# One transposed maximum row per head chunk, indicators built on GpSimd, a new order of score units, and a second output stored in halves, in a four-branch cross attention

**Profiler page.** The page is one execution under the profiler, slowest core; times in us unless marked ns, Lnnn a source line. Parts: engine busy times, 40 slices in busy tenths (PEclk is TensorE's granted clock), DMA queues, the critical chain, the costliest instruction groups (busy, mean ns, idle before and its releaser), DMA issues.

```text
span 46.5 us, 1393 instructions; the slowest of 8 cores (45.5 to 46.5 us)
## 1 busy us (share of the span) xinstructions
PE 40.9 (88%) x570; PEld 30.8 (66%) x570; DVE 29.4 (63%) x73; ACT 22.1 (48%) x49; POOL 15.4 (33%) x35
## 2 busy tenths in 40 slices
PE   0999999999999979999499998998999699999600
PEld 0999986689999958395178757533889585466100
DVE  1986057468809797299982999976896891000700
ACT  0820190079950022791064758994986966204000
POOL 4992000600199930009559200000019970000000
PEclk9999999999999999999999999999999999999999
DMA  0499799999999999999999852100000000000052
GB/s 0 77 341 240 117 266 291 287 282 295 391 357 322 330 290 321 282 374 337 338 254 247 176 164 70 38 0 0 0 0 14 0 0 0 0 0 0 7 190 91
DMA packets 3254, 7.90 MB, mean 170 GB/s; under 512 B 368, under 2 KB 1392, under 8 KB 3248
## 3 DMA queue, kind: packets, MB, share of 16 engines
q1 hardware_dynamic: 3168, 7.67, 55.8%
q10 hardware_dynamic: 80, 0.15, 1.0%
HBM read 7.49 MB, written 0.33 MB: 168 GB/s over the span
## 4 chain that ended last, share of the span: by engine, by line
DMA 32%; PE 18%; issue 18%; SPq 14%; ACT 6%; POOL 3%; DVE 2%; POOLq 1%
DMA wvs<-in_wvs 32%; PE ps L502 6%; PE ps L388 4%; SPq L306 3%; SPq L303 3%; SPq L304 3%; SPq L308 3%; PE ps L456 2%; ACT pT L705 2%; PE ps L481 2%; ACT s L629 2%; PE ps L341 2%; PE ps L499 2%; POOL p L922 2%; POOL p L918 1%
## 5 line engine op out<-in xcount | busy, mean ns | idle before, releaser
L910 POOL TENSOR_TENSOR s<-s,m_g 128x616 f32<-128x616 f32 (+1 forms) x4 | 3.9, 992 | 5.2 <-DVE m_g L734 5.2
L328 PE MATMUL ps<-xq,wq 128*128 128x256 f32 (+1 forms) x18 | 5.4, 448 | 0.0
L508 PE MATMUL ps<-zeros 128*128 128x64 bf16 x76 | 4.2, 242 | 1.1 <-DVE zeros L767 1.1
L508 PEld LDWEIGHTS ps<-zeros 128*128 128x128 bf16 x76 | 4.1, 131 | 1.1 <-DVE zeros L767 1.1
L328 PEld LDWEIGHTS ps<-xq,wq 128*128 128x128 f32 (+1 forms) x18 | 3.8, 227 | 1.2 <-issue 0.7
L634 ACT ACTIVATE pT<-ps 128x1024 f32<-128x1024 f32 x4 | 3.9, 1021 | 0.5 <-PE ps L442 0.5
L760 DVE TENSOR_TENSOR res<-ps,xb 128x320 f32<-128x320 f32 x2 | 1.0, 492 | 4.7 <-PE ps L502 4.7
L918 POOL TENSOR_TENSOR p<-p_small,z_g 128x32 f32<-128x32 f32 x2 | 1.0, 512 | 8.9 <-DVE z_g L859 8.9
L356 PE MATMUL ps<-cc,wkh 128*128 128x154 f32 (+1 forms) x24 | 3.5, 296 | 0.0
L356 PEld LDWEIGHTS ps<-cc,wkh 128*128 128x128 f32 (+1 forms) x24 | 3.1, 172 | 0.1
L734 DVE TENSOR_REDUCE m_g<-s 128x8 f32<-128x616 f32 (+1 forms) x4 | 2.4, 641 | 1.2 <-ACT s L623 1.2
(11 more groups left out here) (104 smaller groups left out, 88.1 us busy)
## 6 DMA issues: line engine op xcount, KB each, us to landing
wks<-in_wks SPq DMA_DIRECT2D x2, 640.0 KB, 9.6
wvs<-in_wvs SPq DMA_DIRECT2D x2, 640.0 KB, 13.8
wv<-in_wv SPq DMA_DIRECT2D x2, 640.0 KB, 17.1
wk<-in_wk SPq DMA_DIRECT2D x4, 256.0 KB, 8.1
xq<-in_xq SPq DMA_DIRECT2D x2, 288.0 KB, 3.9
cc<-in_cc SPq DMA_DIRECT2D x1, 512.0 KB, 6.7
wo<-in_wo SPq DMA_DIRECT2D x2, 160.0 KB
xn<-in_xn SPq DMA_DIRECT2D x1, 320.0 KB, 15.8
```

Source lines behind the costliest of these rows:

```text
L328: mm = nc.tensor.matmul(turned_at(c), wq[rows, k, c * 128:(c + 1) * 128], xq[k][:, 0:T2], start=(k == 0), stop=(k == 1))
L508: nc.tensor.matmul(ps[:, 7, 0:WARM], zeros[:, :], zeros[:, 0:WARM], start=True, stop=True)
L910: nc.gpsimd.tensor_tensor(of_group(s_1[:, n, :, :], g), of_group(s_1[:, n, :, :], g), over_keys(m_g, n + 2, g), ALU.add).then_inc(s_sub[n], 1)
```

**Starting point.**

| | us |
|---|---|
| median of 3 runs | 48.09 (47.97 to 48.24) |
| the profiled execution's own time | 48.25 |
| its span (slowest core of 8; cores 45.5 to 46.5) | 46.5 |
| PE busy | 40.9 (88%) |
| PE weight load busy | 30.8 (66%) |
| DVE busy | 29.4 (63%) |
| ACT busy | 22.1 (48%) |
| POOL busy | 15.4 (33%) |
| DMA | 7.90 MB, mean 170 GB/s |

**Task.**

```python
def _sdpa(q, k, v):
    s = jnp.einsum('bhqd,bhkd->bhqk', q, k) / np.sqrt(HD)
    return jnp.einsum('bhqk,bhkd->bhqd', jax.nn.softmax(s, axis=-1), v)

# x (16, 128, 320), context (16, 128, 512), float32, 20 heads of 16
q = _heads(x @ to_q_w)
h_txt = _sdpa(q, _heads(txt @ to_k_w), _heads(txt @ to_v_w))
h_obj = _sdpa(q, _heads(obj @ to_k_object_w), _heads(obj @ to_v_object_w))
h_oth = _sdpa(q, _heads(oth @ to_k_others_w), _heads(oth @ to_v_others_w))
h_ip = _sdpa(q, _heads(ip @ to_k_ip_w), _heads(ip @ to_v_ip_w))
out = (_merge(h_txt) + _merge(h_obj) + _merge(h_oth) + _merge(h_ip)) @ to_out_w + to_out_b + x
```

**Patch.**

- Chunk maxima stand in one 128-column block of `q_pad` for all heads of both parities and batches, and one transpose turns a chunk, where four did. `maxima_beside_queries` becomes two `scalar_tensor_tensor` operations that scale by the other parity's `half_of` and read the same 128 turned columns for both batches.
- GpSimd writes the indicators (`ind`, `spread_1`) from `row_of`; `g_pad`, `turn_groups` and the copy of its result are gone.
- VectorE lays out both chunks' large key weights; ScalarE, which did chunk 1's, now scales both chunks' queries. Chunk 2's last query projection comes after `last_keys`, and its queries leave after the `kn` copies.
- Unit 3's maxima come from PSUM ahead of unit 2's, and GpSimd and ScalarE take unit 3 first. Unit 4's differences are split around `maxima_beside_queries(0)`.
- `v_pad` has slots so that a value copy takes two instructions, where it took three. The last image-token product moves from GpSimd to VectorE.
- The second batch's output is computed, added and stored in two column halves.
- The order of the weight DMAs is as it was: small value weights ahead of large ones.

```diff
-SLOTS = STRIPS * STRIP
+SLOT = 3 * STRIP
+WIDTH = SLOT // 2
+RESULTS = ((0, slice(0, C)), (1, slice(0, C // 2)), (1, slice(C // 2, C)))
...
-            for b in range(B):
-                sp.wait_ge(res_done, b + 1)
-                sp.dma_start(out_d[b], res[:, b, :]).then_inc(stored, 16)
+            for n, (b, cols) in enumerate(RESULTS):
+                sp.wait_ge(res_done, n + 1)
+                sp.dma_start(out_d[b][:, cols], res[:, b, cols]).then_inc(stored, 16)
...
             def turn_maxima(c):
-                for e in range(2):
-                    for b in range(B):
-                        i = e * B + b
-                        mm = nc.tensor.transpose(maxima_at(c)[:, i * S:(i + 1) * S], padded_queries(e, b, c), ident[:, :])
-                mm.then_inc(m_done[c], 1)
+                nc.tensor.transpose(maxima_at(c), q_pad[:, c * 128:(c + 1) * 128], ident[:, :]).then_inc(m_done[c], 1)
...
+            def output(c, n):
+                b, cols = RESULTS[n]
+                mm = nc.tensor.matmul(outputs_of(n), oT[:, c, b, :], wo[:, c, cols], start=(c == 1), stop=(c == 0))
...
-                for c in range(NC):
+                for c in range(2):
                     project_queries(k, c)
-            pe.wait_ge(ident_set, 1)
-            pe.wait_ge(g_set, B)
-            turn_groups()
+            for k in (0, 2):
+                project_queries(k, 2)
...
             last_keys()
+            project_queries(1, 2)
...
             turned_out(0)
-            weights_in_heads(0, 0)
-            weights_in_heads(0, 1)
-            turned_out(2)
-            weights_in_heads(1, 0)
-            weights_in_heads(1, 1)
+            turned_out(1)
             act.wait_ge(k_done[2], 1)
...
+            turned_out(2)
             scores_out(2)
...
-            first_exponentials(2)
+            first_exponentials(3)
             act.wait_ge(max_small, 1)
...
-            first_exponentials(3)
             act.wait_ge(sub_small, 1)
             nc.scalar.activation(p_small[:, :], p_small[:, :], ACT.Exp, scale=SCALE).then_inc(exp_small, 1)
+            first_exponentials(2)
...
-                nc.vector.tensor_tensor(qt[c][:, :, :].rearrange("p n q -> p (n q)"), maxima_at(c),
-                                        qs[c][:, :, :].rearrange("p n q -> p (n q)"), ALU.add).then_inc(m_out[c], 1)
+                for e in range(2):
+                    nc.vector.scalar_tensor_tensor(qt[c][:, e * B:(e + 1) * B, :], view(maxima_at(c), (0, B), (1, S)), half_of[:, 1 - e:2 - e],
+                                                   qs[c][:, e * B:(e + 1) * B, :], ALU.mult, ALU.add).then_inc(m_out[c], 1)
...
+                for c in range(2):
+                    to, of = in_heads(wkh[g], wk[g], c, part)
+                    nc.vector.tensor_copy(to, of).then_inc(wk_set[c], 1)
...
-            for g in range(2):
-                nc.vector.tensor_tensor(of_group(p_2, g), score_blocks(4, g), over_keys(m_g, 4, g), ALU.add).then_inc(sub_2, 1)
+            last_differences(1)
             maxima_beside_queries(0)
+            last_differences(0)
+            first_sums(3)
             first_sums(2)
-            first_sums(3)
...
+            nc.vector.tensor_tensor(placed((N_TXT, N_LEFT + N_SML), N_IP), view(p_2[:, 0, N_TXT:], (B * N_BIG, EB), (N_BIG, B), (1, N_IP)),
+                                    by_batch(z_g[:, 0, 2, 1, :], N_IP), ALU.mult).then_inc(norm_2, 1)
...
+            for g, (first, n) in enumerate(PLACES[0]):
+                nc.gpsimd.tensor_copy(view(ind[:, 0, 0, first:], (S, EB), (1, n)), view(row_of[:, g:], (2 * G, EB), (0, n))).then_inc(ind_set, 1)
```

More of the change, by code:

```diff
@@ L95, in build @@
         sum_of = sb("sum_of", [128, EB, STRIP])
-        g_pad = sb("g_pad", [128, EB, 128])
-        spread_of = sb("spread_of", [128, EB, 128])
-        ind = [spread_of[:, 2, :], spread_of[:, 0, :]]
+        row_of = sb("row_of", [128, STRIP])
+        ind = sb("ind", [128, 2, B, S])
+        spread_1 = sb("spread_1", [128, 2, S])
         zeros = sb("zeros", [128, 128], BF16)
         wq = sb("wq", [128, 3, NC * 128])
-        q_pad = sb("q_pad", [128, 2 * Q_E])
+        q_pad = sb("q_pad", [128, 2 * 128])
         qs = [sb(f"qs{c}", [128, EB, S]) for c in range(NC)]
@@ L118, in build @@
         c_v = sb("c_v", [128, KC, S])
-        v_pad = sb("v_pad", [128, B, 2, SLOTS])
+        v_pad = sb("v_pad", [128, B, STRIPS * SLOT])
         s_1 = sb("s_1", [128, 2, 2 * EB, N_BIG])
@@ L139, in build @@
         c_in, w_o, xn_in, bias_in = (sem(n) for n in ("c_in", "w_o", "xn_in", "bias_in"))
[L140 to L143, removed]
+        warm, q_cleared, c_cleared, c_small = (
+            sem(n) for n in ("warm", "q_cleared", "c_cleared", "c_small"))
+        ones_set, ident_set, blocks_set, groups_set, row_set, half_set, selk_set, sel_cleared, sel_set, cleared, sums_set = (
+            sem(n) for n in ("ones_set", "ident_set", "blocks_set", "groups_set", "row_set", "half_set", "selk_set",
                              "sel_cleared", "sel_set", "cleared", "sums_set"))
-        sum_cleared = sem("sum_cleared")
+        sum_cleared, spread_set = sem("sum_cleared"), sem("spread_set")
         rest_set, turned_set, cv_cleared, cv_set, kp_set, small_keys_set = (
@@ L148, in build @@
         wq_set = [sem(f"wq_set{k}") for k in range(3)]
-        g_turned, turned = sem("g_turned"), [sem(f"turned{c}") for c in range(NC)]
-        qs_out, ind_out, qu_set = [sem(f"qs_out{c}") for c in range(NC)], sem("ind_out"), sem("qu_set")
+        turned = [sem(f"turned{c}") for c in range(NC)]
+        qs_out, ind_set, qu_set = [sem(f"qs_out{c}") for c in range(NC)], sem("ind_set"), sem("qu_set")
         wk_set = [sem(f"wk_set{c}") for c in range(NC)]
@@ L174, in view @@
             return bass.AP(x.tensor, x.offset, [x.ap[0], *[list(d) for d in dims]])
-        def padded_queries(e, b, c, n=128):
-            first = e * Q_E + b * Q_B + c * 128
-            return q_pad[:, first:first + n]
         def in_heads(to, w, c, part=0):
@@ L221, in maxima_at @@
         def maxima_at(c):
-            return ps[:, (0, 7)[c], :]
+            return ps[:, (0, 7)[c], 0:S]
         def spread_at(n):
@@ L228, in heads_at, with outputs_of @@
             return ps[:, ((4, 5), (2, 3))[c][b], 0:S]
-        def outputs_of(b):
-            return ps[:, (0, 1)[b], 0:C]
+        def outputs_of(n):
+            return ps[:, n, RESULTS[n][1]]
         last_image_scores = pair_of(2)
-        ind_at, ks_at, ks_turned, small_at = (ps[:, n, :] for n in (2, 5, 5, 1))
+        ks_at, ks_turned, small_at = (ps[:, n, :] for n in (5, 5, 1))
         va_at, vb_at, vs_at, sums_at, last_turned, last_heads = (
@@ L265, in in_slots, with slot_of @@
         def in_slots(to, of):
[L267 to L271, removed]
+            yield (view(to, (WIDTH, HP), (HP * WIDTH, 2), (1, HD)),
+                   view(of, (2 * HD, HP), (HD, 2), (1, HD)))
+            yield (view(to[:, 2 * HP * WIDTH:], (WIDTH, HP // 2), (1, HD)),
+                   view(of[:, 256:], (HD, HP // 2), (1, HD)))
+        def slot_of(b, strip, e):
+            first = strip * SLOT + e * STRIP
+            return v_pad[:, b, first:first + STRIP]
         def sets(x):
@@ L293, in group_rows @@
         def group_rows(c, first):
-            return view(q_pad[:, HD + c * 128 + first:], (1, 2), (STRIP, 4), (Q_B, EB))
+            return view(q_pad[:, c * 128 + first:], (1, 2), (2 * G, HP * B))
         @block.sync
@@ L331, in project_queries @@
                     mm.then_inc(turned[c], 1)
[L333 to L336, removed]
             def small_part(g, w, to):
@@ L471, in spread_inverses @@
                             rows = strip_of(n, j)
-                            mm = nc.tensor.matmul(spread_at(n)[:, j, i * S:(i + 1) * S], spread_of[rows, i, :],
+                            keys = spread_1[rows, i // B, :] if i % B else ind[rows, i // B, 0, :]
+                            mm = nc.tensor.matmul(spread_at(n)[:, j, i * S:(i + 1) * S], keys,
                                                   rz[rows, :], start=True, stop=True)
@@ L479, in heads_of @@
                         n, j = 2 * c + strip // 2, strip % 2
-                        first = (4 * c + strip) * STRIP
                         mm = nc.tensor.matmul(heads_at(c, b)[strip * STRIP:(strip + 1) * STRIP, :],
-                                              v_pad[:, b, e, first:first + STRIP], pT[:, n, j, e * B + b, :],
+                                              slot_of(b, 4 * c + strip, e), pT[:, n, j, (1 - e) * B + b, :],
                                               start=(e == 0), stop=(e == 1))
@@ L490, in heads_of_last @@
                             rows = slice(b * 64 + j * STRIP, b * 64 + (j + 1) * STRIP)
-                            first = (8 + j) * STRIP
-                            mm = nc.tensor.matmul(last_heads[rows, :], v_pad[:, b, e, first:first + STRIP],
```

(117 more changed lines are left out.)

15 lines of the change are left out of this document (4 added, 11 removed).

**After the run.** The edit cost 6.1% of the run time.

The changed kernel takes 51.10 us (median of 6 runs, 50.86 to 51.16), the kernel before 48.23 us (median of 6, 47.97 to 53.22): ratio 1.061, 95% interval 1.057 to 1.065. Forecast were 47.9 us and at most 48.4.

What follows compares the result with a forecast made beforehand. The prediction took the first half to be bound by the transfer of the second small value weights, landing at 22.82 us. It summed 48.09 - 0.1 (front) + 0.1 (middle) - 0.2 (tail) = 47.9 us, range 47.4 to 48.4.

Steps and rivals of the forecast that it cites:

- The first half: Before 22.8 us: the kernel waits for the second small value weights, so work taken away gains only 0.0 to 0.2 us.
- The first turned scores: Behind the transfer: one transpose for four and split unit 4 differences start them some 0.3 us earlier, mostly given back.
- a loss of 0.1: The middle, from behind the transfer up to the tail: summed as 0.1 us slower.
- The two query copies: VectorE's query copy, 0.68 us as one operation, was to take 0.93 as two: 0.25 more, twice.
- chunk 1's single transpose: Second transposes were to drop from 0.63 to 0.16 us, with chunk 1's turned scores starting within 0.2 us of before.
- The end: Last VectorE addition 0.27 us for 0.49, last store half as large: 0.2 to 0.3 earlier, less 0.05 for extra matmuls.
- The strongest way to the other side: Longer query copies and a third VectorE product, unhidden before the divisions: 0.25 + 0.25 + 0.3 against 0.3 gained, about 48.5 us.
- a third product on VectorE: The product VectorE takes over, in series before the divisions: 0.3 us in the case for about 48.5 us.
- two terms that were both wrong: The middle, 0.1 us slower, and the tail, 0.2 us faster.

**Why the prediction was wrong.**

The main cause: **TensorE idles 1.0 us between its warm-up and the query projection, and on one to five cores of each execution the projection then runs at 1.2 instead of 2.4 GHz**, 16 products in 7.5 to 7.9 us instead of 4.31. The slowest core sets the time, so one such core is enough: 51.10 against 48.23 us. With the clearing of `v_pad` taken out of GpSimd's start the same kernel took 48.22 us, with 96 instead of 76 warm-up matmuls 48.67, and with TensorE's idle time made by VectorE instead of GpSimd (1.8 to 2.4 us of it) 54.72.

- *The first half.* The prediction said that what the change takes away before 22.8 us, where the second small value weights land, only makes TensorE wait longer for them. This step failed. It looked at what the change removes from the first half and not at what it puts there: the indicators on GpSimd (1.9 us) and a clearing 0.5 us longer, ahead of VectorE's copies of the first query weights. Nothing was priced at the start, where the copies went from 0.58 to as much as 2.27 us. The idea that anything in the first half is absorbed by that transfer holds for the slowest core of before, where the small scores started at 23.54 us; on the other seven they started at 22.42 to 23.06 us, behind VectorE's small keys (L822) and not behind the transfer. Core 3 before:

```profile
22.56 1.33 PEld L388 LDWEIGHTS ps<-k_small,qu 128*128 128x128 f32 x10 [0.52 <-DVE k_small L822]
```

A start 3.4 us late passed through to the end in full: on the slow core 1 of the changed kernel the small scores began at 26.28 us, on its fast cores at 22.85 to 22.88, and the spans are 49.0 and 45.6 us.
- *Why the copies are late.* On every core of the changed kernel they end at 6.22 to 6.25 us, though they begin anywhere from 3.96 to 4.79: the first of the two lasts 1.27 to 2.09 us, until both of GpSimd's clearings (`v_pad` and `c_v`) are through. The Trainium skill, page "SBUF — State Buffer", section "SBUF: two separate sides", says that VectorE in its two-port modes and GpSimd take turns on a shared port pair, which the first holds for its whole instruction while "the other fully blocks"; the trace agrees, 0.39 us becoming 2.09, and the copy waited through two clearings on end.
- *Why the clock.* The kernel before left no idle time, or at most 0.7 us, behind its warm-up. Six of its cores began the projection at the lower level (first product up to 795 ns, against 483 at the full rate), and all were at the full rate by 7.3 us. With 0.8 to 1.4 us of idle time in the same place (24 cores: the changed kernel on two chips, and the kernel before with nothing but its clearing moved and doubled) none changed over in the first six products. The 14 cores that began the projection at the full rate kept it. The 10 that didn't stayed low to 12.9 to 13.9 us in the changed kernel, and to 9.7 to 10.0 us in the other. With 1.8 us and more all eight cores were low, four of them having fallen from the full rate, and three stayed so through the text keys to 18 or 20 us. The Trainium skill, page "TensorE: Matmul & The Clock Gate", Part 1, puts it so: "the default state is throttled, and activity releases the throttle"; the runs agree, since more warm-up work in the same place (96 matmuls, which left at most 0.12 us of idle time on five cores and 0.62 to 0.78 on three) put all eight cores at the full rate.
- *The first turned scores.* The prediction gained 0.3 us there and gave most of it back. Too pessimistic. From the start of the small scores, core 6 of the kernel before reached its first output addition after 19.74 us (23.54 to 43.28; the others 19.74 to 20.16), core 1 of the changed kernel in 19.21 (26.28 to 45.49; the others 19.20 to 19.23): 0.53 us gained at least, where a loss of 0.1 was summed. The single transposes and the split differences brought the first turned scores forward by 0.52 us (4.66 to 4.14 us behind that start) where 0.3 was estimated, 0.35 of it was still there at chunk 1's turned scores, and the last transposes, which no longer wait for a GpSimd product, stood at 0.53 again. The two query copies cost 0.87 us against 0.68, where 0.93 was estimated, and chunk 1's single transpose took 0.33 us where 0.16 was estimated.
- *The end.* The last addition and the last store were to be 0.2 to 0.3 us shorter. Wrong in sign. The additions took 0.95 instead of 1.03 us, but the sync engine issues three stores in 1.32 us, where two took 0.88, and from the first addition to the end it is now 3.5 us (45.49 to 49.0) against 3.2 (43.28 to 46.5): 0.3 us lost.
- *The strongest way to the other side*, about 48.5 us (its own terms add up to 48.6), was drawn with longer query copies and a third product on VectorE. They weren't it: the copies cost 0.2 us each and the product 0.56 us, where 0.3 was put down, and the stretch that they stand in got shorter all the same.

Without the clock loss the forecast's size was about right, though by two terms that were both wrong: the stretch from the small scores to the first output addition and the end together give 0.53 - 0.27 = 0.26 us on that pair of cores, where 0.1 was summed. The kernel with the clearing moved took 48.22 us, 1.3% less than the kernel before on the same chip, but with an interval from 0.2 to 2.3%. What decides whether a core is at the full rate when the idle time comes stays open in part. A warm-up that reached it early is one way in, but in the changed kernel cores 3, 4 and 6 had warmed up as long (to 5.29 us) and idled as long (0.98 to 1.00 us) as cores 1, 2 and 7, and were at the full rate behind it.

**What to carry to other kernels.**

A warm-up must reach up to the first real matmul: follow that matmul's operands back over every engine, and for each instruction added or made longer ahead of them ask whether the warm-up still covers the wait; some spare warm-up matmuls cost far less than a gap (48.67 against 51.10 us, on two chips). Clearings and other filler on GpSimd belong where VectorE isn't about to copy between SBUF tiles, even though they are on another engine. And with eight cores look at all spans before any row: two groups of cores, with the same rows and other durations, point to something that no sum over the program's own rows will show.

**What was not expected of the hardware.**

- Idle time of 1 us costs over 3 us on the cores that it strikes (spans of 49.0 against 45.6), and 2 us cost up to 7 (up to 52.7 against 45.6): TensorE was then kept almost fully busy and still didn't get back to its full rate before 13 to 14 us, and before 12.5 to 20 us with the longer gap.
- A core that is at the full rate when the idle time comes keeps it through 1.0 to 1.4 us, but not through 2.1 to 2.4: there cores whose warm-up had ended at 4.65 to 5.01 us fell all the same.
- The granted clock of the records can be 1.00 through a stretch at the lower level. With about 2 us of idle time put behind the warm-up, core 2 showed 1.00 with products of 634 ns (379 at the full rate). Core 0 of the same execution showed 0.50 with 632 ns; its warm-up matmuls had ended early, at 4.8 us instead of 5.3, and its first products took 483 and 379 ns, so it had risen and then fell. The durations of one line on two cores tell; the mean clock doesn't.
- VectorE's clearing seems to hold GpSimd up as well: in the run where VectorE made the idle time by clearing `s_1` (1.66 us), on the four cores where that clearing began first, at 4.92 to 5.04 us, a small GpSimd copy issued just ahead of it lasted 2.20 to 2.31 us and ended some 0.2 us behind the clearing; on the four others it took 0.19 us.
